# An adapter's weight maximum taken to bf16 and asked for earlier, and a low-rank transpose placed later, in a four-layer kernel

### What does this kernel compute?

```python
x = x + einsum('bct,bcd->bdt', x, W0[adapter])                         # L0, adapter: one of 16 per batch row
x = x + x @ W1.T + 0.5 * (x @ A1[label]) @ B1.T                        # L1, rank 32
x = x + einsum('bsi,boi->bso', x, W2[adapter])                         # L2, a 1024x1024 weight per adapter
x = x + x @ W3.T + 2.0 * sum_e gate[e] * (x @ A3[e].T) @ B3[e].T       # L3, top 2 of 8 experts, rank 16
```

### What does the change do?

Within the first half of L2's columns, the row is now made ahead of block 5 and the spread ahead of block 7; before, the row stood between the halves and the spread ahead of block 2 of the second. The column, the row's maximum, the ones and the identity of this path are bf16, and the row is a matmul against the identity in place of an fp32 transpose. The scale uses only the exponent of the maximum. In L1 the transpose of the low-rank rows goes from behind block 3 to behind block 5 of the first half, and the first half's low-rank product from behind that half to the end of L1. The second adapter of a tile that has two, and the first tile, keep their fp32 path.

```diff
+        wmax16 = sb("wmax16", [P, 1], BF16)
+        wrow16 = sb("wrow16", [1, 1], BF16)
+        ones16 = sb("ones16", [1, P], BF16)
+        ident16 = sb("ident16", [P, P], BF16)
...
-            def weight_max(i, column, pieces=NCHUNK):
+            def weight_max(i, column, out=wmax[:, 0:1]):
 
                 dve.wait_ge(partmax_ready, i * UNITS + UNITS)
-                nc.vector.tensor_reduce(wmax[:, 0:1], partmax[:, column:column + pieces], X, ALU.max).then_inc(wmax_ready, 1)
+                nc.vector.tensor_reduce(out, partmax[:, column:column + NCHUNK], X, ALU.max).then_inc(wmax_ready, 1)
...
             def next_scale(t, n, prior, slot):
 
                 with dve.If(n > 0):
-                    weight_max(at_adapter(prior), 0)
+                    weight_max(at_adapter(prior), 0, wmax16[:, :])
                 dve.drain().then_inc(tmax_ready, 1)
                 dve.wait_ge(trow_done, t)
-                nc.vector.tensor_reduce(wrow[:, 0:1], psU[0:1, ROW_AT:ROW_AT + P], X, ALU.max).then_inc(trowmax_ready, 1)
+                nc.vector.tensor_reduce(wrow16[:, :], psU[0:1, ROW_AT:ROW_AT + P], X, ALU.max).then_inc(trowmax_ready, 1)
...
+            LOW_FIRST, LOW_SECOND = range(6), range(6, K)
...
-                product(xT[0], w1, 0, FIRST)
+                product(xT[0], w1, 0, LOW_FIRST)
 
                 pe.wait_ge(hgT_copied, t - 1)
                 low_transpose(t)
-                product(xT[0], w1, 0, SECOND)
-                low_rank1(t, 0)
+                product(xT[0], w1, 0, LOW_SECOND)
                 product(xT[0], w1, 1, range(K))
-                low_rank1(t, 1)
+                for n in range(HALVES):
+                    low_rank1(t, n)
...
             def next_row(t):
                 pe.wait_ge(tmax_ready, t)
-                nc.tensor.transpose(psU[0:1, ROW_AT:ROW_AT + P], wmax[:, 0:1], ident).then_inc(trow_done, 1)
+                nc.tensor.matmul(psU[0:1, ROW_AT:ROW_AT + P], wmax16[:, :], ident16[:, :], start=True, stop=True
+                                 ).then_inc(trow_done, 1)
 
             def next_cast(t):
                 pe.wait_ge(trowmax_ready, t)
-                nc.tensor.matmul(psU[:, CAST_AT:CAST_AT + 1], ones[:, :], wrow[:, 0:1], start=True, stop=True
+                nc.tensor.matmul(psU[:, CAST_AT:CAST_AT + 1], ones16[:, :], wrow16[:, :], start=True, stop=True
                                  ).then_inc(tcast_done, 1)
+
+            ROW_BLOCK, CAST_BLOCK = 5, 7
 
             def layer2_half(t, variant, n, adapter_next):
 
                 for v in range(4):
                     with pe.If(variant == v):
                         for k in range(K):
-                            if n == 1 and k == 2 and adapter_next:
-                                next_cast(t)
+                            if n == 0 and adapter_next:
+                                if k == ROW_BLOCK:
+                                    next_row(t)
+                                if k == CAST_BLOCK:
+                                    next_cast(t)
...
                 layer2_half(t, variant, 0, x1_next)
-                if x1_next:
-                    next_row(t)
                 layer2_half(t, variant, 1, x1_next)
```

More of the change, by code:

```diff
@@ L1003, in _ @@
             nc.vector.memset(ones[:, :], 1.0)
+            nc.vector.memset(ones16[:, :], 1.0)
+            nc.vector.memset(wmax16[:, :], 0.0)
             nc.vector.memset(winvtop[:, :], 1.0)
@@ L1012, in _ @@
             nc.vector.tensor_copy(identh[:, :], ident)
+            nc.vector.tensor_copy(ident16[:, :], ident)
             nc.vector.tensor_copy(vals[:, 0:1], iotac)
```

### What does the profiler show before the change?

One profiled execution on the slowest core, in us unless ns is written; L12 is line 12 of the kernel. 1 busy time (PEld: TensorE's weight loads), 2 busy tenths in 40 slices (PEclk: granted clock), 3 DMA queues, 4 the chain that ended last, 5 costly groups with the idle time before them and its releaser, 6 DMA issues.

```text
span 1311.9 us, 22770 instructions
## 1 busy us (share of the span) xinstructions
PE 1235.4 (94%) x6771; PEld 595.8 (45%) x6772; DVE 684.8 (52%) x1682; ACT 532.8 (41%) x613; POOL 45.1 (3%) x71
## 2 busy tenths in 40 slices
PE   3779999999999999999998999999999999999987
PEld 1334444544444544444443444444444444444433
DVE  5864466335547435554664547345446436355452
ACT  5772464115244126524655144125253234262431
POOL 0100000000000000000000000000000000000000
PEclk8779999999999999999999999999999999999999
DMA  7603663436353355635644362354363363553611
GB/s 282 223 1 66 178 194 65 81 81 193 76 181 65 81 142 132 193 77 179 186 133 134 78 184 57 81 165 109 70 204 67 61 193 65 140 148 67 192 33 33
DMA packets 216071, 160.38 MB, mean 122 GB/s; under 512 B 198032, under 2 KB 198160, under 8 KB 206832
## 3 DMA queue, kind: packets, MB, share of 16 engines
q1 hardware_dynamic: 207408, 97.17, 33.2%
q10 hardware_dynamic: 8640, 62.92, 12.4%
HBM read 95.57 MB, written 16.78 MB: 86 GB/s over the span
## 4 chain that ended last, share of the span: by engine, by line
PE 70%; issue 6%; DVE 5%; ACT 4%; DVEq 3%; DMA 3%; ACTq 3%; SPq 0%
PE psY L1242 36%; PE psZ L1366 22%; PE psZ L1372 3%; PE psY L1256 3%; DMA x2T<-parts 3%; PE psZ L1190 2%; DVEq L802 2%; PE psS L1225 2%; DVE xs L885 1%; DVE w L785 1%; ACT parts L492 1%; ACT x3T L499 1%; ACTq L551 1%; DVE xs L872 1%; PE psS L1233 1%
## 5 line engine op out<-in xcount | busy, mean ns | idle before, releaser
L1242 PE MATMUL psY<-w,x1T 128*128 128x512 f16 x1584 | 363.9, 385 | 0.6 <-DVE w L785 0.6
L1242 PE MATMUL psY<-w,x3T 128*128 128x512 f16 x1488 | 331.6, 380 | 6.6 <-DVE xs L872 6.6
L1366 PE MATMUL psZ<-w,x2T 128*128 128x512 f16 x1296 | 293.2, 381 | 6.3 <-DMA x2T<-parts 6.3
L1242 PEld LDWEIGHTS psY<-w,x1T 128*128 128x128 f16 x1584 | 153.8, 99 | 179.4 <-issue 10.4
L1242 PEld LDWEIGHTS psY<-w,x3T 128*128 128x128 f16 x1488 | 143.5, 98 | 189.9 <-DVE xs L872 18.3
L1366 PEld LDWEIGHTS psZ<-w,x2T 128*128 128x128 f16 x1296 | 124.6, 98 | 153.1 <-issue 10.1
L857 DVE SCALAR_TENSOR_TENSOR parts<-xs,scale,parts 128x1024 f16<-128x1024 f32 x96 | 123.2, 1284 | 101.7 <-ACT parts L492 101.7
L785 DVE SCALAR_TENSOR_TENSOR w<-raw,wscale,w 128x2048 f32 (+1 forms) x64 | 148.0, 2350 | 39.1 <-ACT w L448 39.1
L448 ACT ACTIVATE w<-raw,wscale 128x2048 f32 (+1 forms) x64 | 124.7, 1995 | 89.8 <-DVE wscale L700 80.4
L492 ACT ACTIVATE parts<-xs,scale 128x1024 f16<-128x1024 f32 x96 | 110.2, 1148 | 61.1 <-DVE scale L824 52.9
L499 ACT ACTIVATE x3T<-xs 128x1024 bf16<-128x1024 f32 x30 | 31.7, 1057 | 240.1 <-DVE xs L885 240.1
(11 more groups left out here) (182 smaller groups left out, 842.7 us busy)
## 6 DMA issues: line engine op xcount, KB each, us to landing
raw<-in_W ACTq DMA_DIRECT2D x60, 1024.0 KB, 7.8
xs<-in_x SPq DMA_DIRECT2D x64, 256.0 KB, 3.4
out<-xs SPq DMA_DIRECT2D x64, 256.0 KB, 3.0
w<-in_W SPq DMA_DIRECT2D x8, 1024.0 KB, 9.3
raw<-in_W SPq DMA_DIRECT2D x4, 1024.0 KB, 11.5
w<-in_W SPq DMA_DIRECT2D x64, 16.0 KB, 2.1
w<-in_A SPq DMA_DIRECT2D x1, 640.0 KB, 3.9
w<-in_A SPq DMA_DIRECT2D x1, 544.0 KB, 11.5
```

Source lines behind the costliest of these rows:

```text
L1242: nc.tensor.matmul(psY[:, n * BANK:n * BANK + BANK], xt[:, xp, k, :], w[:, wp, k * D + n * BANK:k * D + n * BANK + BANK], start=(k == 0 an ...
L1366: last = nc.tensor.matmul(psZ[:, cols], xT[1][:, xp, k, :], weights2(v, wp, k, n), start=start, stop=stop)
```

### How fast was the old version?

| | |
|---|---|
| median of 3 runs | 1312.36 us (1310.45 to 1312.58) |
| profiled execution | 1313.66 us, span 1311.9 us |
| PE busy | 1235.4 us, 94% of the span |
| VectorE busy | 684.8 us, 52% |
| ScalarE busy | 532.8 us, 41% |
| chain that ended last | PE 70%, DVE 5%, ACT 4%, DMA 3% |

### What was expected?

TensorE, busy 94% of the span, was taken to bound the kernel, with short waits on VectorE. Savings of 12 + 10 + 3 - 2 = 23 us gave 1289 us, between 1280 and 1304.

### Did it help?

The edit saved 1.6% of the run time.

| | before | after |
|---|---|---|
| median | 1311.4 us (1308.87 to 1312.58, 4 runs) | 1290.23 us (1289.19 to 1291.85, 4 runs) |
| ratio, 95% interval | | 0.9842 [0.9822, 0.9862] |
| span of the profiled execution | 1311.9 us | 1290.1 us |
| PE busy | 1235.4 us, 94% | 1226.3 us, 95% |
| share of PE in the chain that ended last | 70% | 81% |

The kernel is 1.6% faster, by 21.2 us. In the changed kernel L1248 is the product of L1 and L3, L1379 that of L2, L1354 the row, L1359 the spread, L1270 the low-rank transpose, L789 an adapter's low part, L889 the add of x3, L876 the add of x2.

The account below looks back on a forecast made before the run.

Parts of the forecast that it names:

- The pair in bf16: In L2, row and spread in bf16 keep some 0.2 of 0.59 us: about 0.4 us less in each of 30 tiles, 12 us.
- VectorE's order: Scale about 2 us earlier in L2, add of x3 and low-rank rows some 1.6 us sooner: about 10 of 14.4 us gone.
- this longest wait: The longest TensorE wait for the low-rank rows, 4.1 us, was put to the start of the kernel.
- The wait for x2: TensorE's 6.6 us of waits for x2, added by VectorE behind the remaining low parts, should halve: 3 us.
- L1's later transpose: In L1 the transpose stands 1.3 us later; with the earlier scale it should end about 10 of 14.4 us of wait.
- The row's own wait: In L2 ahead of block 5, the row waits for VectorE's maximum in tiles running later: 2 us lost in all.
- The way to a slower kernel: Maximum late in most tiles: TensorE stands about 1 us ahead of block 5 in each of 30, near 1319 us; slower 0.07.

### Why was the prediction right in its sum and wrong in its largest term?

The forecast was 1289 us, between 1280 and 1304; measured were 1290.23 us, 0.9842 [0.9822, 0.9862] of before.

**Main cause.** The row and the spread stand earlier in L2, so the scale of the next adapter is known sooner, VectorE is through with the first low part when L2 ends, and the add of x3 starts 11.12 us into L2 instead of 12.60. TensorE's waits that hang on this work go. With these places alone, in fp32 and with L1 as it was, the kernel took 1292.84 us beside 1309.8, which is 17.0 of the 21.2 us; the waits for the low-rank rows fell from 14.4 us to 4.1 and those for x2 from 6.6 to 3.4 (with the whole change to 2.8 and 4.4). VectorE, busy for 52% of the span before, set the pace in about half of the tiles, because it does its work in the order in which the program gives it: L2 had ended at about 628.9 us, and the add started at 630.52, when the low part ahead of it was through. The Trainium skill says in "Trainium Architecture — The Big Picture", section "Inside one NeuronCore", that each engine has an instruction stream of its own and that the engines synchronize only through semaphores. This trace agrees: TensorE waited where it needed VectorE's rows, 0.73 us at a time, and ran on elsewhere. That the order on VectorE held the add back is read from the trace; a kernel with the add put ahead of the low part was not run.

**The pair in bf16: the step that failed.** It was estimated that bf16 would leave some 0.2 of the 0.59 us that the row and the spread cost in an L2, 0.4 us less in each of 30 tiles, 12 us. No row showed what a pair in bf16 costs, so nothing stood behind the 0.2. The 0.59 was itself a little high: it took 0.213 us for a product, from the difference of two durations, where the starts give 0.216, and with that the fp32 pair costs 0.11 + 0.40 = 0.51. In bf16 it costs 0.24 + 0.21 = 0.45: the spread fell, but the row, as a bf16 matmul within the first half, costs more than the fp32 transpose, which costs 0.11 in the new place too. L2 got shorter by 0.06 us in most tiles and by 0.26 in the four in which the two halves of the rows use different adapters (11.23 to 10.98): 2.2 us over 29 tiles. With the pair back in fp32 at the new places L2 takes 2.8 us more, and the kernel took 1293.55 us. In bf16 the weight load of the row begins 0.42 us after the load ahead of it has ended, and the row starts with it; the load of the fp32 transpose shows no such gap. In fp16 it is as in bf16 (1288.85 us, L2 again 10.82), so bf16 among fp16 products is not the reason. What holds that load back stays open: the change went from a transpose to a matmul and from four bytes to two at once, and a bf16 transpose was not tried.

**VectorE's order: right, and mis-sized the other way.** About 10 us of wait for the low-rank rows were forecast to go; 11.6 went. But L1 shortened by 15.7 us. Of these, 12.2 lie in 13 tiles, 0.94 each, and with the places alone L1 is as short there (11.54 us). The forecast took the total of the waits, in which each of these counts 0.73 us; read from starts such a wait cost 0.93.

The other 3.5 us lie in one tile, and they are not VectorE's order: with the places alone its L1 took 18.23 us, beside 18.44 before and 14.96 with the whole change, and with L1's order put back 17.52. The transpose stands later there, so TensorE stood for 2.8 us and not for 4.1. The forecast put this longest wait to the start of the kernel; it stood in the middle, at 712.8 us, in the tile after one whose rows use two adapters, where the next adapter's high part waits for L2's end. Behind it 5.4 us ran at a granted clock of 0.51, the level of 1.2 GHz: the 12 products there started 0.43 us apart and not 0.216, about 2.6 us more. "TensorE: Matmul & The Clock Gate" of the Trainium skill, in the section "What's actually happening", says that the clock has two levels and falls when TensorE has been idle. The trace agrees, in that the clock of 0.51 came right behind the wait. In the changed kernel the clock stayed at 1.00 behind its 2.8 us; in two other kernels with the same wait it did not (0.74 and 0.76 over some 7 us), so part of these 3.5 us is luck. And 1.2 of them came back as a longer wait for x2. The wait for x2 was forecast to lose 3 of 6.6 us; the stage lost 2.7, about 4 in the 13 tiles less the 1.2 in this one.

**L1's later transpose: next to no gain beside the rest.** The forecast named it with the earlier scale as if both were needed. With L1's order put back, the kernel took 1289.93 us beside 1290.23 with the whole change. With the later transpose alone it took 1308.32 beside 1309.82 (0.9987 [0.9973, 1.0001]): there the wait for the low-rank rows fell from 14.4 to 2.8 us and the wait for x2 rose from 6.6 to 18.4. The two ways to end the first wait overlap, and only the one that moves VectorE's work ends the second as well.

**The row's own wait: allowed for, and nearly absent.** 2 us were set against the case that the maximum is late for block 5. In the tile shown it is made 2.44 us into L2 and through at 2.59, and the row's weight load begins at 3.33. In three tiles VectorE released that load 0.1 us late, 0.3 us in all. The way to a slower kernel, 1 us in each tile, did not open.

**The sum.** Forecast 12 + 10 + 3 - 2 = 23 us. Measured in 29 tiles 2.2 + 15.7 + 2.7 - 0.8 = 19.8 us (L2, L1, the wait for x2, L3's product with what follows it), and some 2 us of the 21.8 between the spans outside them, 1.4 of it in the last tile, where the same two waits got shorter. That the total came out near was luck: a term of 12 us that was ten too high met one that was nearly six too low and an allowance that was hardly needed.

### What carries over to other kernels?

When a busy engine waits a little at two places in a row for the same helper, look at what the helper does ahead of both: here moving the consumer later only handed the wait on, and moving the helper's work earlier ended both. A small instruction in a full stream is priced by the starts of the large ones around it, not by its own duration, and so is a wait; a cheaper type need not make the instruction cheaper there. A single long wait may cost the clock behind it as well, so read the granted clock of the stretch that follows.

### What did the runs show of the hardware that was not expected?

- A one-row matmul among 128x512 ones, which start 0.216 us apart, costs 0.24 us in bf16 and in fp16, and as an fp32 transpose 0.11; the spread costs 0.40 us in fp32 (two weight loads and two matmuls) and 0.21 in bf16 or fp16 (one each). A 128x96 fp16 transpose costs 0.06.
- Waits of 2.8 us at the same point of the program left the clock at 1.00 in the changed kernel and in the one with fp16, and were followed by a stretch at less in the one with L1's move alone (0.76 over 713 to 720 us) and in the one with fp32 (0.74 over 705.9 to 712.5). The waits of 4.1 us were followed by the lower level, in the kernel before (0.51 over 5.4 us), with the places alone (0.53 over 5.3) and, for about eight products, with L1's order put back (0.67 over 701.6 to 706.8).
